# A decoder's second self attention: the second copy of the transposed weights moves from VectorE to ScalarE

### What does this kernel compute?

```python
x = x + _L1_attn_ref(_layernorm(x, axis=-1), L1_attn_gamma, L1_attn_Wq, L1_attn_Wkv, L1_attn_Wo)

def _L1_attn_ref(x, gamma, Wq, Wkv, Wo):
    kv_input = x
    xn = layer_norm(x, gamma)
    q = xn @ Wq
    k, v = jnp.split(kv_input @ Wkv, 2, axis=-1)
    q = q.reshape(B, S, HEADS, DIM_HEAD).transpose(0, 2, 1, 3) * SCALE
    sim = jnp.einsum('bhid,bjd->bhij', q, k)
    sim = jnp.where(j_idx > i_idx, neg, sim)
    attn = jax.nn.softmax(sim, axis=-1)
    out = jnp.einsum('bhij,bjd->bhid', attn, v)
    return out.transpose(0, 2, 1, 3).reshape(B, S, HEADS * DIM_HEAD) @ Wo
```

### Which lines change?

`copy_pT` made both copies on VectorE. Now VectorE makes only the first (`copy_pT_low`), and ScalarE makes the second (`copy_pT_high`) between its fourth and fifth exponential of the next batch. One semaphore becomes two, and the waits on it follow.

```diff
-        pn_ready, pT_done, pT_ready = ph.sem("pn_ready"), ph.sem("pT_done"), ph.sem("pT_ready")
+        pn_ready, pT_done = ph.sem("pn_ready"), ph.sem("pT_done")
+        pT_low_ready, pT_high_ready = ph.sem("pT_low_ready"), ph.sem("pT_high_ready")
...
         def score(pe, b, k):
             since(pe, masked_ready, 2 * (b - 1) + k + 1)
-            since(pe, pT_ready, 2 * (b - 2) + k + 1)
+            since(pe, (pT_low_ready, pT_high_ready)[k], b - 1)
...
             @block.vector
             def _(dve):
-                def copy_pT(b, k):
-                    dve.wait_ge(pT_done, 2 * b + k + 1)
-                    since(dve, o_done, 2 * (b - 1) + k + 1)
-                    nc.vector.tensor_copy(pT[:, HALF * k:HALF * k + HALF, :].rearrange("p (a h) s -> p a (h s)", a=2),
-                                          score_ps[0:S, 2 * k:2 * k + 2, 0:4 * S]).then_inc(pT_ready, 1)
+                def copy_pT_low(b):
+                    dve.wait_ge(pT_done, 2 * b + 1)
+                    since(dve, o_done, 2 * (b - 1) + 1)
+                    nc.vector.tensor_copy(pT[:, 0:HALF, :].rearrange("p (a h) s -> p a (h s)", a=2),
+                                          score_ps[0:S, 0:2, 0:4 * S]).then_inc(pT_low_ready, 1)
...
-                copy_pT(0, 0)
-                copy_pT(0, 1)
+                copy_pT_low(0)
                 invert_sums(dve, 1, 0)
...
                     if b + 1 < B:
-                        copy_pT(b + 1, 0)
+                        copy_pT_low(b + 1)
                     if b + 2 < B:
                         find_shift(dve, b + 2, 1, p[b % 2])
-                    if b + 1 < B:
-                        copy_pT(b + 1, 1)
                     if b + 2 < B:
                         invert_sums(dve, b + 2, 0)
...
             @block.scalar
+                def copy_pT_high(b):
+                    act.wait_ge(pT_done, 2 * b + 2)
+                    since(act, o_done, 2 * (b - 1) + 2)
+                    nc.scalar.activation(pT[:, HALF:H, :].rearrange("p (a h) s -> p a (h s)", a=2),
+                                         score_ps[0:S, 2:4, 0:4 * S], ACT.Copy).then_inc(pT_high_ready, 1)
+
                 for b in range(-1, B - 1):
                     if b + 2 < B:
-                        exp(act, b + 2, range(0, 8), p[b % 2])
+                        exp(act, b + 2, range(0, 4), p[b % 2])
+                    copy_pT_high(b + 1)
+                    if b + 2 < B:
+                        exp(act, b + 2, range(4, 8), p[b % 2])
                         exp(act, b + 2, range(8, 12), p[b % 2])
                     copy_o(b + 1, 0)
...
             def transpose_p(b, k):
-                        pe.wait_ge(pT_ready, 2 * (b - 1) + k + 1)
+                        pe.wait_ge((pT_low_ready, pT_high_ready)[k], b)
...
             def weigh_values(b, k):
-                    pe.wait_ge(pT_ready, 2 * b + k + 1)
+                    pe.wait_ge((pT_low_ready, pT_high_ready)[k], b + 1)
```

### Where does the old version spend its time?

One profiled execution on the slowest core, in us unless ns is written; L12 is line 12 of the kernel. 1 busy time (PEld: TensorE's weight loads), 2 busy tenths in 40 slices (PEclk: granted clock), 3 DMA queues, 4 the chain that ended last, 5 costly groups with the idle time before them and its releaser, 6 DMA issues. The chain is left out here.

```text
span 1643.6 us, 31946 instructions
## 1 busy us (share of the span) xinstructions
PE 1566.8 (95%) x11142; PEld 1290.0 (78%) x11142; DVE 1105.8 (67%) x2522; ACT 806.2 (49%) x2265; POOL 555.3 (34%) x593
## 2 busy tenths in 40 slices
PE   7999898999999999999999998999999899988997
PEld 6877696788888888888888877999988777655675
DVE  6466546777777777777777764455665488847796
ACT  2365434555455455555555541365413577853442
POOL 1022212443434443434434342444350134354100
PEclk9999999999999999999999999999999999998999
DMA  3110153000000000100101103566410000020000
GB/s 107 32 56 1 38 211 113 25 25 24 24 19 24 24 14 16 24 24 24 24 24 42 41 1 119 178 236 224 160 50 22 27 1 2 1 63 1 1 23 23
DMA packets 75753, 85.82 MB, mean 52 GB/s; under 512 B 33650, under 2 KB 69714, under 8 KB 72978
## 3 DMA queue, kind: packets, MB, share of 16 engines
q1 hardware_dynamic: 74130, 81.02, 15.7%
q0 software_dynamic: 1536, 3.67, 0.7%
HBM read 66.19 MB, written 18.48 MB: 52 GB/s over the span
## 5 line engine op out<-in xcount | busy, mean ns | idle before, releaser
L785 POOL TENSOR_TENSOR l0x_p_even<-l0x_p_even,l0x_inv 112x488 f32<-112x488 f32 x128 | 132.8, 1067 | 322.6 <-DVE l0x_inv L914 322.6
L1063 ACT ACTIVATE l0x_p_even<-l0x_p_even,l0x_low 112x488 f32<-112x488 f32 x128 | 88.7, 695 | 137.1 <-DVE l0x_low L904 137.1
L891 DVE TENSOR_TENSOR l0x_kT_lo<-l0x_proj_ps,l0x_kT_hi 128x488 fp32r<-128x488 f32 x128 | 85.2, 667 | 67.0 <-ACT l0x_kT_hi L1053 67.0
L1268 PEld LDWEIGHTS l0x_oT_ps<-l0x_pT,l0x_v 122*64 122x64 f32 x2048 | 99.9, 138 | 23.2 <-issue 22.0
L1268 PE MATMUL l0x_oT_ps<-l0x_pT,l0x_v 122*64 122x112 f32 x2048 | 113.8, 265 | 0.8 <-DVE l0x_pT L910 0.8
L785 POOL TENSOR_TENSOR l0f_x<-l0f_x,l0x_inv 112x488 f32<-112x488 f32 x90 | 89.4, 1020 | 73.9 <-DVE l0x_inv L914 73.9
L1063 ACT ACTIVATE l0f_x<-l0f_x,l0x_low 112x488 f32<-112x488 f32 x90 | 62.4, 694 | 104.3 <-DVE l0x_low L904 104.3
L1230 PE MATMUL l0x_proj_ps<-l0x_wkv_hi,l0x_kvT_hi 128*122 128x512 f32 x256 | 106.2, 415 | 1.2 <-DVE l0x_kvT_lo L872 0.9
L1221 PE MATMUL l0x_proj_ps<-l0x_kvT_hi,l0x_wkv_hi 128*128 128x488 f32 x256 | 104.3, 408 | 0.0
L1232 PE MATMUL l0x_proj_ps<-l0x_wkv_hi,l0x_kvT_lo 128*122 128x512 f32 x256 | 101.1, 395 | 0.0
L1231 PE MATMUL l0x_proj_ps<-l0x_wkv_lo,l0x_kvT_hi 128*122 128x512 f32 x256 | 101.0, 395 | 0.0
(11 more groups left out here) (448 smaller groups left out, 4459.5 us busy)
## 6 DMA issues: line engine op xcount, KB each, us to landing
l0f_w<-in_l0f_w SPq DMA_DIRECT2D x21, 1024.0 KB, 4.4
kept_q<-l0x_q_out SPq DMA_DIRECT2D x32, 224.0 KB, 2.1
l0x_q_in<-kept_q SPq DMA_DIRECT2D x32, 224.0 KB, 3.9
l0x_c_rows<-in_ctx SPq DMA_DIRECT2D x16, 375.0 KB
l1x_gram_context<-in_ctx SPq DMA_DIRECT2D x10, 375.0 KB
sorted_x<-l0f_x SPq DMA_DIRECT2D x1, 2816.0 KB, 10.7
l0f_xs<-sorted_x SPq DMA_DIRECT2D x21, 128.0 KB, 2.3
sorted_y<-l0f_z SPq DMA_DIRECT2D x21, 128.0 KB, 2.2
```

Of the source, the lines that this page charges most:

```text
L785: nc.gpsimd.tensor_tensor(p_of(j, a, last), p_of(j, a, last), inv[:, j % 2, a:a + 1].broadcast_to([S, KEYS]), ALU.mult).then_inc(pn_ready, 1)
L891: nc.vector.tensor_tensor(kT_lo[:, i, :], proj_ps[:, K_BANK[i], 0:KEYS], kT_hi[:, i, :].bitcast(F32), ALU.subtract).then_inc(k_lo_ready, 1)
L1063: nc.scalar.activation(p_of(j, a, last), p_of(j, a, last), ACT.Exp, scale=-1.0, bias=low[:, h:h + 1], accum_out=total[:, h:h + 1]).then_in ...
L1268: done = nc.tensor.matmul(oT_ps[a * DH:(a + 1) * DH, 0, (i % 4) * S:(i % 4 + 1) * S], v[:, t, (2 * i + a) * DH:(2 * i + a + 1) * DH], pT[: ...
```

### How long did it take before?

| | |
|---|---|
| time, median of 3 runs | 1648.91 us (1648.47 to 1651.84) |
| profiled execution | 1645.41 us, span 1643.6 us |
| this attention's batch loop | about 1306 to 1450 us of the span |
| PE, PEld, DVE busy in 1371.60 to 1388.80 (17.20 us) | 17.12, 12.11, 14.28 us |
| ACT busy in the same stretch | 13.18 us |
| TensorE's granted clock in it | 1.00 |

### What happened to the run time?

The kernel now needs 0.73% more time.

| | before | after |
|---|---|---|
| time, median | 1648.85 us (4 runs, 1648.47 to 1651.84) | 1660.12 us (4 runs, 1659.59 to 1662.17) |
| ratio after/before | | 1.0073, 95% interval 1.0055 to 1.0091 |
| profiled execution, its span | 1645.41 us, 1643.6 us | 1662.17 us, 1660.4 us |

A forecast was written before the change was run, and what follows sets the result against it. The prediction took alternating ScalarE and VectorE work to bound each 8.92 us round. Fourteen rounds of 0.83 us gave 11.6 us, less a little in the first: 1648.9 + 11 = 1660 us, 8 times in 10 between 1656 and 1663.5.

The forecast's parts named there:

- the ring of ScalarE and VectorE: Second self attention: shift, sixteen exponentials, second reciprocal, second masking, first maximum, next shift close each 8.92 us round.
- neither part has slack: Of each 8.92 us round in the second self attention, 6.48 us are ScalarE's and 2.44 us VectorE's, without slack.
- the path through the scores: Second self attention: VectorE's second copy, weighing matmuls and next scores bind instead; 1638 us; chance of faster 0.05.
- this one start: VectorE's second reciprocal starts 0.03 us after the last sum is read, right at the exponentials' end and not earlier.
- VectorE's copy is not in the ring: The copy taken from VectorE stands behind the shift, so it is outside the 8.92 us round's closing chain.
- ScalarE's copy adds 0.83 us to a round: Ahead of ScalarE's fifth exponential, a copy like one of 0.917 us, overlapping by about 0.09 us, adds about 0.83 us.
- The transposes that the copy needs are done by then: Transposes feeding ScalarE's copy should be done when four exponentials have run, so no wait was added.
- 14 rounds, and a little back in the first one: Batches 2 to 15: 14 x 0.83 = 11.6 us; a little returns in round one, without VectorE's two copies in a row.
- The forecast of 11 us: Whole kernel: growth of 11 us, from 1648.9 to 1660 us.
- The strongest other side: VectorE's second copy, weighing and next scores bind; weight load idles 0.77 us; 10.8 us saved, 1638 us; faster 0.05.

### Why was the prediction right?

The main cause of the 11.3 us (1648.85 to 1660.12 us) is that the copy was put into a ring in which ScalarE and VectorE take turns: VectorE's shift releases sixteen exponentials, and the last of them releases VectorE's second reciprocal, behind which, in program order, stand a masking and a maximum, and then the next shift. An instruction put on ScalarE ahead of the last exponential lengthens each round by the time from its start to the next start. This was shown by one added copy of 112x896 elements at two places of the kernel before (with one wait of ScalarE for a load, ahead of the loop, in both): between the fourth and the fifth exponential the kernel took 1660.59 us (ratio 1.0075, 1.0055 to 1.0095), behind the last exponential 1648.53 us (ratio 1.0004, 0.9990 to 1.0017), with ScalarE busy for the same 7.75 us in a round. The round grew from 8.92 to 9.76 us in the first and stayed at 8.92 us in the second; the change itself made it 9.72 us.

Point by point:

- *The round of 8.92 us is closed by the ring of ScalarE and VectorE, and neither part has slack.* This held. With ScalarE's copy cut to 8 columns (so part of the computation was left out) and VectorE's copy still away, the round was 8.98 us and the kernel took 1649.14 us, no less than the 1648.23 us of the kernel before beside it. But it had been read from one place, the reciprocal that started 0.03 us after the last sum was read, and this alone did not prove it: VectorE had just waited 1.24 us for TensorE's scores, and the masking of them, right ahead of the reciprocal, ended 0.11 us before it. The prediction named the path through the scores as its rival and set this one start against it, which was too little to tell the two apart; the run with the small copy, where VectorE waited 0.42 us for the last sum and the round was no shorter, settled it.
- *VectorE's copy is not in the ring.* This held: the part of the ring on VectorE is 2.44 us before and after, because the copy stands behind the shift. VectorE's busy time in a round fell from 7.46 to 6.51 us, and its idle time rose from 1.46 to 3.21 us, by what it saved and by the round's growth. It now waits 1.75 and 1.16 us before its two reciprocals, with no wait listed there before, and 0.20 us for TensorE's scores, where it was 1.24 us.
- *ScalarE's copy adds 0.83 us to a round, from a copy of 128x896 elements that took 0.917 us, less an overlap of 0.09 us.* It added 0.80 us: the copy was 0.89 us long, and the next exponential started 0.79 us after it.
- *The transposes that the copy needs are done by then.* This held: in the round read above the second half's transposes, in TensorE's record, ended at 1381.06 us (1380.11 + 0.95), and the copy started at 1381.91 us, right behind the fourth exponential, with no wait of its own.
- *14 rounds, and a little back in the first one.* From the first exponential of batch 1 to the last reciprocal the loop grew by 10.72 us: 13 rounds gave 10.32 us, the last batch's exponentials 0.79 us, and the first round gave 0.39 us back: it had taken 10.11 us and now took 9.72 us, the length of the later ones. The forecast of 11 us was for the whole kernel, which grew by 11.3 us, within the 1656 to 1663.5 us stated.
- *The strongest other side: the ring through VectorE's second copy, the weighing and the next scores, 0.77 us a round, 1638 us.* The wait was there and fell from 0.77 to 0.23 us: the weighing's 8 matmuls took 1.72 us, where they had taken 1.97 us. But the next second masking still had to wait for the reciprocal, so nothing came of it. How much TensorE itself would allow below 8.92 us stays open, since no run here shortened ScalarE's part.

By busy time the change looks reasonable: in a round of 8.92 us VectorE was busy for 7.46 us and ScalarE for 6.91 us, so work goes from the fuller engine to the emptier one. The two windows, of one round each, before and after (stretch, length, then busy us of PE, PEld, DVE, ACT and POOL, granted clock, DMA):

```profile
1379.21:1388.13 8.92, 8.89 (x74) 6.31 (x73) 7.46 (x13) 6.91 (x35) 3.37 (x2) 1.00 0.01 2
...
1380.40:1390.12 9.72, 8.84 (x74) 6.37 (x73) 6.51 (x12) 7.71 (x36) 3.37 (x2) 1.00 0.01 2
```

The Trainium skill, "Perfetto Trace Analysis", section "Optimizing Scalar/DVE Operations", says that where VectorE is saturated, offloading some work to ScalarE may make sense. Here its condition was not met: VectorE stood idle for 1.24 us of each round waiting for scores, and with its copy taken away and only 8 columns put on ScalarE the round was no shorter (8.98 us). What ScalarE had free was one gap of 2.01 us at a fixed place, up to the next first exponential at 1388.13. By the order of the round the copy could not have gone there for this batch without holding up the weighing, which began at 1381.53; no run here tried it.

### What carries over to other kernels?

When work moves to an engine with idle time, look at where in the round that idle time lies: one copy of 0.94 us cost 0.84 us a round between two exponentials and nothing behind the last one, at the same busy time of ScalarE (7.75 us a round). Two engines that wait for each other in every round (here 2.01 us of ScalarE for a shift, and VectorE's reciprocal right at the end of the sums) form a ring, whose length is the sum of both parts, however idle each of them is. For an instruction added inside the ring, the sum is the number of rounds times the time from the instruction's start to the next start, read from a like instruction of the same trace. An instruction that starts right at another engine's end is a sign of such a ring and no proof: look at what stands just ahead of it in its own engine's order, and confirm with a run that shortens one of the two paths.

### What did the runs show of the hardware?

ScalarE made the copy out of PSUM in 0.89 us, where VectorE took 1.09 us for the same 112x896 elements; the faster engine was the wrong place for it all the same. A ScalarE instruction's record overlaps the next one's start: 0.89 us long and 0.79 us to the next start for this copy, 0.15 and 0.06 us for one of 8 columns. The Trainium skill, "Perfetto Trace Analysis", section "Optimizing Scalar/DVE Operations", says of the fixed overhead of a ScalarE or VectorE instruction that a profile shows about twice the engine's busy time for it, since the half that acknowledges the writes overlaps with the next instruction. These records agree with an overlap, of about 0.1 us; that it is the acknowledging, no run here shows.
